# Attention logits by four column groups of the array and moved by transfers, and a last stage unrolled with early turning

**Profiler page.** The page is one execution under the profiler, slowest core; times in us unless marked ns, Lnnn a source line. Parts: engine busy times, 40 slices in busy tenths (PEclk is TensorE's granted clock), DMA queues, the critical chain, the costliest instruction groups (busy, mean ns, idle before and its releaser), DMA issues. The chain is left out here.

```text
span 4131.9 us, 81822 instructions
## 1 busy us (share of the span) xinstructions
PE 3416.9 (83%) x17800; PEld 2164.5 (52%) x17800; DVE 2932.9 (71%) x7684; ACT 2105.1 (51%) x7981; POOL 2322.9 (56%) x1939
## 2 busy tenths in 40 slices
PE   4788884999999999999999996458787877488888
PEld 3566662455555555555555553236555555355555
DVE  7666663667666667666666674249888888599998
ACT  4444442565555556556555653136666666433333
POOL 3677775443444344434443440448888888676676
PEclk9999999999999989999999996579999999799999
DMA  2222222122222222222222220159999999400000
GB/s 58 51 57 57 57 57 53 46 63 55 57 67 57 56 61 62 57 57 63 61 59 56 66 59 29 34 132 218 201 199 201 193 202 200 78 17 16 23 4 9
DMA packets 415820, 324.90 MB, mean 79 GB/s; under 512 B 189299, under 2 KB 340109, under 8 KB 415410
## 3 DMA queue, kind: packets, MB, share of 16 engines
q1 hardware_dynamic: 294015, 204.82, 17.9%
q0 software_dynamic: 121520, 117.34, 16.4%
HBM read 215.66 MB, written 106.25 MB: 78 GB/s over the span
## 5 line engine op out<-in xcount | busy, mean ns | idle before, releaser
L1095 POOL DMA_INDIRECT room<-src_rows,room x416 | 394.5, 948 | 877.7 <-DMA room<-in_order 612.0
L1315 ACT ACTIVATE room<-ps 128x164 f32<-128x164 f32 (+7 forms) x1105 | 423.0, 409 | 721.6 <-PE ps L1521 375.3
L1941 POOL DMA_INDIRECT aggs<-room x416 | 651.9, 1567 | 161.4 <-issue 78.1
L1149 DVE TENSOR_TENSOR room<-ps,room 128x512 f32<-128x512 f32 x520 | 329.0, 682 | 373.1 <-PE ps L1432 372.7
L597 POOL DMA_INDIRECT in_order<-room x416 | 410.4, 986 | 220.6 <-issue 124.4
L1138 DVE SCALAR_TENSOR_TENSOR room<-ps,room 128x128 f32<-128x128 f32 (+1 forms) x1664 | 447.0, 334 | 90.7 <-PE ps L1449 65.7
L1095 POOL DMA_INDIRECT room<-dst_rows,room x416 | 394.8, 949 | 140.5 <-issue 140.5
L1449 PE MATMUL ps<-room 96*128 96x480 f32 x832 | 384.7, 585 | 2.7 <-DVE room L1138 1.4
L1363 ACT ACTIVATE room<-ps,room 128x32 f32<-128x32 f32 (+1 forms) x1664 | 330.3, 315 | 39.9 <-PE ps L1440 35.3
L2349 ACT ACTIVATE room<-ps 128x500 f32<-128x500 f32 (+1 forms) x350 | 169.9, 499 | 345.0 <-PE ps L2411 283.5
L2054 PE MATMUL ps<-room 128*128 128x352 f32 x832 | 325.5, 474 | 0.0
(11 more groups left out here) (326 smaller groups left out, 7352.8 us busy)
## 6 DMA issues: line engine op xcount, KB each, us to landing
room<-proj_rows SPq DMA_DIRECT2D x416, 272.0 KB
sums<-room SPq DMA_DIRECT2D x416, 82.0 KB
room<-in_order SPq DMA_DIRECT2D x208, 52.0 KB, 2.0
aggs<-room SPq DMA_DIRECT2D x108, 78.1 KB
room<-aggs SPq DMA_DIRECT2D x20, 390.6 KB
proj_rows<-room SPq DMA_DIRECT2D x27, 265.6 KB
in_order<-room POOLq DMA_INDIRECT x416, 2.2
room<-src_rows,room POOLq DMA_INDIRECT x416
```

What stands on the lines that cost most here:

```text
L1095: nc.gpsimd.indirect_dma_start(to[b][:, t * D:(t + 1) * D], None, table, bass.IndirectOffsetOnAxis(ap=e_pay[q][:, t, c:c + 1].bitcast(I32) ...
L1149: nc.vector.tensor_tensor(by_tile(prod[k]), ps[:, at:at + 2, 256 * half:256 * half + 256].rearrange("p b (i e) -> p b i e", i=2), by_tile( ...
L1315: nc.scalar.activation(out_, in_, ACT.Copy, scale=scale).then_inc(ev.sem, 1)
L1941: nc.gpsimd.indirect_dma_start(aggs[t], bass.IndirectOffsetOnAxis(ap=m_first[k.off % 4][:, t:t + 1], axis=0), m_msg[b][:, t, :], None, com ...
```

**Timings so far.**

| | before |
|---|---|
| median of 3 runs | 4139.2 us (4138.79 to 4141.29) |
| profiled execution, its own time | 4133.46 us |
| span of the profile | 4131.9 us |
| granted TensorE clock, mean | 0.924 |
| PE busy | 3416.9 us (83%) |
| PEld busy | 2164.5 us (52%) |
| DVE busy | 2932.9 us (71%) |
| ACT busy | 2105.1 us (51%) |
| POOL busy | 2322.9 us (56%) |

**Computes.**

```python
# layer 0, on every edge (H = 4 heads)
a = (m1_s @ W_alpha).reshape(e, H, AS_)
a = jnp.where(a > 0, a, 0.2 * a)
a = jnp.sum(a * alpha_dot, axis=-1, keepdims=True)      # the logits: 4 for an edge
amax = jax.ops.segment_max(a, dst, num_segments=n)
ex = jnp.exp(a - amax[dst])
...
# layer 1, end: for every node, with agg the summed messages
a0, a1 = _split(agg)               # 64 scalars, 32 vectors
x0, x1 = _split(node_features)
out0 = (jnp.einsum('eu,ev,uvw->ew', x0, a0, w000) + INV_SQRT3 * jnp.einsum('euk,evk,uvw->ew', x1, a1, w110)) / np.sqrt(fan0)
out1 = (jnp.einsum('eu,evk,uvw->ewk', x0, a1, w011) + jnp.einsum('euk,ev,uvw->ewk', x1, a0, w101)) / np.sqrt(fan1)
ud0, ud1 = _lin(x0, x1, lu0, lu1)
return node_features + _merge(out0 + ud0, out1 + ud1)
```

**Patch.** In the edge stage the logits are made with the head weights standing in the array and the edges streamed through it: tile t's four logits go to partitions 32t to 32t+3 of the result, 128 edges along the row. ScalarE copies these 128 columns, and SyncE sends four transfers in each step that put the rows into the batch's array, where before ScalarE copied 16 columns and TensorE turned a whole batch. The scan of a batch waits for those transfers.

In the last stage the loop over blocks is written out. The turning of the next tile's `cat` stands between the quads of this one, the product `bilinear` of the next tile stands ahead of this tile's end, and the first quad of the next tile behind it. VectorE may overwrite a half of `q` once its own quads are turned. The addition that completes `q`'s third part is GpSimd's instead of VectorE's. The tables of messages of blocks 1 to 4 are added by adding transfers that GpSimd starts, and ScalarE copies them to their places.

```diff
@@ -253,8 +253,7 @@
 tg = part(WE)[0:96]
 gv = part(WE)[0:96]
 ht = [part(T * HW).rearrange("p (t c) -> p t c", t=T) for _ in range(8)]
-logit_all = part(H * TB)
-logit = logit_all.rearrange("p (h t) -> p h t", h=H)
+logit_rows = [part(Q) for _ in range(2)]
 rank_all = part(H * TB)
 ranks_of = rank_all.rearrange("p (h t) -> p h t", h=H)
...
-spread, spread_kept = event("spread"), event("spread_kept", 3)
+spread, spread_kept = event("spread"), event("spread_kept", 2)
+logits_moved = ring("logits_moved", 2, 16 * T)
...
+        def move_logits(j):
+            u = j.off % 8
+            if u == 0:
+                wait(sp, fin_step, batch_in(j).back(1), 3)
+                settle(sp, 1)
+            wait(sp, lg_kept, j, 0)
+            settle(sp, 1)
+            for t in range(T):
+                sp.dma_start(b_logit[T * u + t:128:TB, :], logit_rows[j.b][32 * t:32 * t + H, :]).then_inc(logits_moved.of(j), 16)
         def body(j):
             n, k = j.ahead(3), j.back(LAG)
             if n.exists():
                 load(n)
             if k.exists():
                 store(k)
+            if j.exists():
+                move_logits(j)
...
-        def scan_tiles(s):
+        def scan_tiles(s, last):
             wait(dve, spread_kept, s)
+            wait(dve, logits_moved, last.back(1))
+            wait(dve, logits_moved, last)
...
-                keep(b_logit, ps[:, 7, 0:128], spread_kept)
                 keep(b_rank, ps[:, 7, 128:256], spread_kept, -LOW)
...
                 u = j.off % 8
-                keep(logit[:, :, T * u:T * u + T], ps[:, 2, 0:T * H].rearrange("p (t h) -> p h t", t=T), lg_kept)
+                wait(act, logits_moved, j.back(2))
+                keep(logit_rows[j.b], ps[:, 2, 0:Q], lg_kept)
...
-                tr(ps[:, 7, 0:128], logit_all, ident[:, :])
                 tr(ps[:, 7, 128:256], rank_all, ident[:, :])
...
+                settle(pe, 2)
                 for t in range(T):
-                    ins = mm(ps[:, 2, t * H:(t + 1) * H], rl[:, t * Q:(t + 1) * Q], wLr, start=True, stop=True)
+                    ins = mm(ps[32 * t:32 * t + H, 2, 0:Q], wLr, rl[:, t * Q:(t + 1) * Q], start=True, stop=True)
...
+tab_sum = [part(NJ * D)[0:P].rearrange("p (j c) -> p j c", j=NJ) for _ in range(2)]
...
+EARLY = 7
+def quad_slot(j, k):
+    return Group(0, 1 + (QUADS + 1) * j + k + (1 if k >= EARLY and j < NT - 1 else 0), 2, (QUADS + 1) * NT)
+def cat_slot(j):
+    return Group(0, 0 if j == 0 else 1 + (QUADS + 1) * (j - 1) + EARLY, 2, (QUADS + 1) * NT)
+def quad(j, k):
+    return Group(0, QUADS * j + k, 1, QUADS * NT)
...
-        def load(c):
-            wait(sp, cats_made, c.back(1))
-            for k in range(T):
-                rows_v = aggs[k][0:N, :].rearrange("(p j) c -> p j c", p=P)
-                sp.dma_start(tab5[k], rows_v[:, bass.ds(c.number(NJ), NJ), :]).then_inc(aggs_loaded.sem, 16)
-        load(Group(0, 0, 1, NBLOCK))
+        def rows_of(k, c):
+            return aggs[k][0:N, :].rearrange("(p j) c -> p j c", p=P)[:, NJ * c:NJ * c + NJ, :]
+        for k in range(T):
+            sp.dma_start(tab5[k], rows_of(k, 0)).then_inc(aggs_loaded, 16)
         for c in range(1, NBLOCK):
-            load(Group(0, c, 1, NBLOCK))
+            if c > 2:
+                wait(sp, cats_made, block_at(c - 2))
+            sp.dma_start(tab_sum[c % 2], rows_of(0, c)).then_inc(sums_begun[c - 1], 16)
         for c in range(NBLOCK):
             n = slice(NJ * c, NJ * c + NJ)
-            wait(sp, block_added, Group(0, c, 1, NBLOCK))
+            wait(sp, block_added, block_at(c))
             sp.dma_start(out.rearrange("(p j) c -> p j c", p=P)[:, n, :], xs[:, n, :]).then_inc(blocks_stored, 16)
         sp.wait_ge(blocks_stored, 16 * NBLOCK)
     @block.gpsimd
     def _(pool):
         pool.wait_ge(x_copied, 1 + 3)
-        pool.wait_ge(scaled5, 5)
-        def body(j):
-            if j.off % NJ == 0:
-                wait(pool, cats_made, block_of(j))
-            for k in (1, 2):
-                wait(pool, q110_made, j.back(1))
-                l, r = outer_product(of(x1, j, slice(k * CV, (k + 1) * CV)),
-                                     a1x1[:, bass.ds(j.number(1), 1), k, 0:CV].rearrange("p o c -> p (o c)"))
-                nc.gpsimd.tensor_tensor(q_part[k - 1].rearrange("p (u v) -> p u v", u=CV), l, r,
-                                        ALU.mult).then_inc(q_rest.sem, 1)
-            wait(pool, q_rest, j, 1)
-            nc.gpsimd.tensor_tensor(q_part[0], q_part[0], q_part[1], ALU.add).then_inc(q_rest.sem, 1)
-            for k in range(3):
-                zk = zbuf[k % 2].rearrange("p (w s) -> p w s", s=2 * CV)
-                wait(pool, z_made, j, k)
-                nc.gpsimd.tensor_tensor(zk[:, :, 0:CV], zk[:, :, 0:CV], zk[:, :, CV:2 * CV],
-                                        ALU.add).then_inc(z_halved.sem, 1)
-        tiles(pool, body)
+        def product(j, k):
+            if j % NJ == 0 and k == 1:
+                wait(pool, cats_made, block_at(j // NJ))
+            if k == 1:
+                wait(pool, q110_made, tile(j - 1))
+            else:
+                wait(pool, q_rest, tile(j - 1))
+            l, r = outer_product(x1[:, j, k * CV:(k + 1) * CV], a1x1[:, j, k, 0:CV])
+            nc.gpsimd.tensor_tensor(q_part[k - 1].rearrange("p (u v) -> p u v", u=CV), l, r, ALU.mult).then_inc(q_rest.sem, 1)
+            if k == 2:
+                wait(pool, q_rest, tile(j), 1)
+                nc.gpsimd.tensor_tensor(q_part[0], q_part[0], q_part[1], ALU.add).then_inc(q_rest.sem, 1)
+        def halve(j, k):
+            zk = zbuf[k % 2].rearrange("p (w s) -> p w s", s=2 * CV)
+            wait(pool, z_made, tile(j), k)
+            nc.gpsimd.tensor_tensor(zk[:, :, 0:CV], zk[:, :, 0:CV], zk[:, :, CV:2 * CV], ALU.add).then_inc(z_halved.sem, 1)
+        def add_table(c, k):
+            if k == 1:
+                pool.wait_ge(sums_begun[c - 1], 16)
+            else:
+                pool.wait_ge(sums_added[c - 1], 16 * (k - 1))
+            rows = aggs[k][0:N, :].rearrange("(p j) c -> p j c", p=P)[:, NJ * c:NJ * c + NJ, :]
+            nc.gpsimd.dma_start(tab_sum[c % 2], rows, accum_op=ALU.add).then_inc(sums_added[c - 1], 16)
...
+        product(0, 1)
+        product(0, 2)
+        for j in range(NT):
+            wait(pool, q_started, tile(j))
+            wait(pool, q_rest, tile(j))
+            nc.gpsimd.tensor_tensor(q[:, Q0:Q0 + Q1], q[:, Q0:Q0 + Q1], q_part[0], ALU.add).then_inc(q110_made.sem, 1)
+            halve(j, 0)
+            halve(j, 1)
+            if j + 1 < NT:
+                product(j + 1, 1)
+            halve(j, 2)
+            if j + 1 < NT:
+                product(j + 1, 2)
+            if j // NJ + 1 < NBLOCK and j % NJ < T - 1:
+                add_table(j // NJ + 1, j % NJ + 1)
...
-        def take_block(c):
-            wait(dve, aggs_loaded, c)
-            agg = tab5[0]
+        def first_block():
+            dve.wait_ge(aggs_loaded, 16 * T)
             for k in range(1, T):
                 if k > 1:
-                    wait(dve, aggs_added, c, k - 2)
-                o = agg if k < T - 1 else tab5[T - 1]
-                nc.vector.tensor_tensor(o, agg, tab5[k], ALU.add).then_inc(aggs_added.sem, 1)
-            wait(dve, aggs_added, c)
-            agg, at = tab5[T - 1], bass.ds(c.number(NJ), NJ)
-            nc.vector.tensor_copy(x0a0[:, at, CS:2 * CS], agg[:, :, 0:CS]).then_inc(cats_made.sem, 1)
+                    dve.wait_ge(aggs_added, k - 1)
+                nc.vector.tensor_tensor(tab5[0 if k < T - 1 else T - 1], tab5[0], tab5[k], ALU.add).then_inc(aggs_added, 1)
+            dve.wait_ge(aggs_added, T - 1)
+            agg = tab5[T - 1]
+            nc.vector.tensor_copy(x0a0[:, 0:NJ, CS:2 * CS], agg[:, :, 0:CS]).then_inc(cats_made.sem, 1)
             for k in range(3):
-                nc.vector.tensor_copy(a1x1[:, at, k, 0:CV], agg[:, :, CS + k * CV:CS + (k + 1) * CV]).then_inc(cats_made.sem, 1)
...
-        def body(j):
-            u = j.off % NJ
-            if u == 0:
-                wait(dve, cats_made, block_of(j))
-            if u == 1 and block_of(j).back(1).exists():
-                add_block(block_of(j).back(1))
-            if u == 2 and block_of(j).ahead(1).exists():
-                take_block(block_of(j).ahead(1))
+            wait(dve, block_added, block_at(c), 1)
+            nc.vector.tensor_tensor(v, v, slots[:, n, :, :], ALU.add).then_inc(block_added.sem, 1)
+        for j in range(NT):
+            if j % NJ == 0:
+                wait(dve, cats_made, block_at(j // NJ))
             q000(j, 0)
-            if j.back(1).exists():
-                total(j.back(1), 2)
             q000(j, 1)
-            wait(dve, q110_made, j.back(1))
-            l, r = outer_product(ps[0:P, 6, CS:CS + CV],
-                                 a1x1[:, bass.ds(j.number(1), 1), 0, 0:CV].rearrange("p o c -> p (o c)"))
-            nc.vector.tensor_tensor(q[:, Q0:Q0 + Q1].rearrange("p (u v) -> p u v", u=CV), l, r,
```

(174 more changed lines are left out.)

48 lines of the change are left out of this document (23 added, 25 removed).

**Predicted.** VectorE was taken to bound the last stage's tile, TensorE close behind. From 4139 us, minus 58 (last stage), minus 27 (logits), plus 35 (later scan) gave 4089, so 4090 us, range 4040 to 4125 us.

**Effect.** Change in run time: -2.2%.

The changed kernel takes 4045.45 us, the median of three runs (4043.72 to 4051.42), against 4139.2 us before: a ratio of 0.9776, 95% interval 0.9753 to 0.9798, faster by 94 us. Forecast were 4090 us; the time lies inside the range of 4040 to 4125 us, near its lower end. The profiled execution has a span of 4049.6 us and a mean granted TensorE clock of 0.928.

A forecast was written before the change was run, and what follows sets the result against it.

The forecast's parts named there:

- The bound of the last stage: Last stage: VectorE, busy 371 of 400 us, 20.1 us a tile, bounds the tile; TensorE, 18.1 us, is close behind.
- the size of the last stage: Last stage: 25 tiles, each 2.3 us shorter, a forecast gain of 58 us.
- The period of a tile: Last stage: time from tile to tile, forecast to fall from 21.6 us to 19.3 us.
- The early turning: Last stage: turning the next tile's cat early covers TensorE's waits for ScalarE; no separate size given.
- the table sums of four blocks: Last stage: 26 of 32.6 us of table sums leave VectorE; with the 1.42 us addition, 2.5 us a tile.
- near 18 us: Last stage: after the change VectorE, GpSimd and TensorE were all to stand near 18 us a tile.
- shorter logits: Edge stage: 0.39 us wait for logits less 0.13 us longer copy, 0.26 us in 104 steps, 27 us gained.
- the later scan: Edge stage: scan waits for logit transfers behind four chained stores; 13 batches at 2.7 us, 35 us lost.
- The delay of the scan: Edge stage: stores from 1513.36 us, 1.3 us of issues, about 2 us to land; scan starts near 1524.8 us.
- The rival for a slower kernel: Scan delay costs 52 us, logits give nothing, GpSimd holds last-stage tile at 21 us, gaining 15: 4176 us; slower 0.09.

**Why the prediction was right in direction and half of the size.**

The kernel got faster by 94 us, some 50 us were forecast. The main cause: in the last stage VectorE sets the pace, and a tile fell from 21.2 to 17.6 us because VectorE was busy for 68 us less in its tiles and stood idle for 16 instead of 35 us. The stage shrank from 558.8 to 468.0 us. The edge stage had no part in it: with its whole change taken back the kernel took 4047.6 us, the same time.

**The bound of the last stage was read rightly.** The prediction took VectorE, busy in 371 of 400 us, as what bounds a tile, and TensorE as close behind. With the new order kept and VectorE's additions and table sums put back, VectorE was busy in 457 of 461 us, and the kernel took 4088.3 us.

**The step that missed is the size of the last stage, 58 us forecast and 91 us measured.** The period of a tile after the change was put at 19.3 us and measured at 17.6 us. The forecast gain of a tile was 2.3 us: 2.5 us of VectorE's work less, and 0.2 us more of idle time. The measured gain was 3.6 us: 2.8 us of work and 0.8 us of idle time. So of the 1.3 us that were missing, 1.0 us is idle time and 0.3 us the price of the work.

- *The idle time was left standing.* The prediction let VectorE's idle time grow from 1.5 to 1.7 us a tile; it fell to 0.65 us. The profile before showed what could end: VectorE waited some 3.5 us for the bilinear product in single tiles, 33.5 us in the stage. The early turning was named, but only as cover for TensorE's own waits, and no time was given for what it takes from VectorE's. With TensorE's order as before and VectorE relieved of its work the kernel took 4076.4 us, a gain of 63 us, and VectorE was idle for 45 us of its tiles. With the new order and the work left on VectorE it took 4088.3 us, a gain of 48 us, and VectorE was idle for 4 us. Both together gave 94 us.
- *The work was priced too low, and its price depends on GpSimd.* The prediction counted 26 us for the table sums of four blocks, four fifths of the stage's 32.6 us, and nothing for the copies behind them. In the tiles these sums took 29.6 us and the copies 11.3 us, 41 us in all. Put back into the new order they cost 21 us: three of the four blocks then missed GpSimd's work and took 3.03 us for three sums, while the one that met it took 8.46 us. With all of VectorE's work put back it was busy for 457 us and not 477 us as before, so 19 of the 68 us are not work that moved but instructions that got shorter. The same holds the other way: GpSimd's halving additions, which add the two halves of the second product, went from 2710 to 2441 ns when VectorE's addition from two SBUF operands was gone, and back to 2712 ns when it was put back. GpSimd, forecast at about 18 us a tile by adding one instruction of 2.5 us and the issues, came to 16.0 us of busy time. The Trainium skill, in "SBUF — State Buffer", section "Who interferes with whom", states that an instruction of VectorE with two SBUF inputs contends with one of GpSimd that reads SBUF, and that the order of issue decides which of them is held up. The trace agrees: beside GpSimd's products three sums took 7.48 us, with GpSimd idle 3.03 us.
- *TensorE was not near 18 us.* Its busy time fell from 17.9 to 16.4 us a tile with the same matmuls. Most of that is the bilinear product, whose 200 matmuls went from a mean of 752 to 615 ns at a median of 593 and 592 ns; single ones took 1217 ns, twice that. So a part of what looked like TensorE's load was time at the lower of its two levels, 1.2 instead of 2.4 GHz, and the granted clock rose from 0.92 to 0.96 in the tiles. It went with TensorE's order and not with the work taken off VectorE: the mean was 697 ns with the old order and the work off, and 619 ns with the new order and the work on. How much of VectorE's ended waits comes from this was not taken apart.

**The edge stage: both halves were found, both too small, and their errors cancelled.** Forecast were 27 us gained by shorter logits and 35 us lost by the later scan, a net loss of 8 us; the trace has 44 gained and 45 lost, a net of 1 us. That the sum came near is luck. The gain in an ordinary step was forecast from ScalarE's wait for the logits, 0.39 us in the one step read, less 0.13 us for the longer copy. It came to 0.48 us. ScalarE's wait had been 0.47 us in the mean of the stage and went away whole, and the copy grew from 184 to 267 ns only. On TensorE the eight matmuls fell from 1.06 to 0.40 us, while its later waits for ScalarE's row copies grew only from 29.8 to 39.0 us in 1500 us.

The matmuls are short because they run side by side. In the changed kernel's trace four matmuls that stream 128 columns against weights of the full width stood in 0.60 us, the first of them 0.27 us, so each further one added 0.11 us. At that pace eight would take about 1.0 us, an estimate from these two numbers, and the eight logit matmuls stood in 0.40 us. The Trainium skill has in "TensorEngine Tiling (Array Packing)", section "Theoretical Speedup", up to a fourfold rate where a dimension is 32 or less. The trace agrees in kind, 0.40 us for what would be about 1.0 us one after another, but the ends of matmuls are modelled, and it gives no exact factor.

**The delay of the scan was forecast to 0.1 us, partly by luck, and its price was put too low.** From the start of the four stores, each waiting for the one before, to the scan 11.4 us were forecast and 11.3 us measured. The stores took 7.6 us where 8.1 us were read. The issues of the four logit transfers were put at 1.3 us, which no row showed, and took 2.2 us; the landing was put at 2 us and took 1.25 us. VectorE stood idle for 11.8 us ahead of the scan. A batch's step got 3.8 us longer where 2.7 us were forecast. That the place behind the stores is the cause is shown: with the transfers issued ahead of them the kernel took 3977.7 us, and the step fell from 28.1 to 22.2 us. So that place cost 71 us in 12 steps, more than the 45 us by which the step grew, because without it the step is some 2 us shorter than before the change. Of this, one turning of the logits on TensorE is 0.47 us; the rest wasn't taken apart.

**The rival for a slower kernel** had GpSimd, with its added work, hold the tile at 21 us. GpSimd had 16.0 us of work in a tile of 17.6 us, and the only trace of it is 13 us in the whole stage in which VectorE waited for its halving additions.

**What to carry to other kernels.**

Where a stage's bounding engine has idle time in it, ask of each reordering which of those waits it ends, and ask it apart from the work that is taken off. The two gains need not add up: here they were 63 and 48 us alone and 94 us together. Before an instruction of VectorE is priced, look at what GpSimd does at the same moment: three sums of the same size took 7.48 or 3.03 us by their neighbours. A small transfer that something waits for must not stand in an engine's program behind transfers that wait for each other: moving four of them ahead was worth 68 us.

**What the runs showed of the hardware.**

- Three VectorE sums of two SBUF tiles (125x800, float32) took 7.48 us beside GpSimd's tensor operations and 3.03 us with GpSimd idle. Two GpSimd products in the same moment took 5.28 us, where one takes 1.92 us in the median. An SBUF copy of 125x320, 0.36 us apart, took 2.23 us when it began during a GpSimd addition, and ended 0.2 us behind it.
- Four float32 products with four columns of weights each, shown as eight matmuls, streaming 128 columns into four column groups, took 0.40 us. With the 128 columns as weights and four streamed, each with its weight load of 192 ns, they took 1.06 us.
- An adding transfer of a 125x800 block occupied GpSimd for 0.86 us to issue, 10.3 us in all for twelve.
